# The first block's modulation by VectorE from rows that a matrix product leaves in PSUM, with the preparation of the weights reordered around it

## The edit

The silu column of the first sequence is spread over 128 columns (`c_bc`), and a product with it leaves the first two modulation rows in PSUM, the same on all 128 partitions. VectorE applies them to the first block; GpSimd still modulates the other blocks, from rows read back from DRAM. The modulation matrix is loaded in two parts. The weight pieces and the scaling of the output weights move to other places in the programs of ScalarE and VectorE, the output weights are loaded in two halves in the first two steps, and the first two projections of step 0 stand ahead of the transposes of the decays.

```diff
+        c_bc = xw[:, 0, :]
         pj = [pb(f"pj{i}") for i in range(2)]
...
-            sp.dma_start(cs_t[:, :, :], c_t).then_inc(s["mod_in_loaded"], 16)
-            sp.dma_start(wm.rearrange("p (k n) -> p k n", k=KH), w_mod.rearrange("(k p) n -> p k n", p=P)
-                         ).then_inc(s["mod_in_loaded"], 16)
+            sp.dma_start(cs_t[:, :, :], c_t).then_inc(s["c_loaded"], 16)
+
+            def load_wm(cols, done):
+                sp.dma_start(wm.rearrange("p (k n) -> p k n", k=KH)[:, :, cols],
+                             w_mod.rearrange("(k p) n -> p k n", p=P)[:, :, cols]).then_inc(done, 16)
+
+            load_wm(slice(0, T), s["wm_loaded0"])
             sp.dma_start(xt[:, :, :], x[0:T, :].rearrange("(c p) n -> p c n", p=P)).then_inc(s["x_loaded"], 16)
...
+            load_wm(slice(T, MOD), s["wm_loaded1"])
...
-            sp.dma_start(w_o[:, :, :], w_out.rearrange("(t p) n -> p t n", p=P)).then_inc(s["wo_loaded"], 16)
+
+            def load_wo(half):
+                cut = slice(half * YT // 2, (half + 1) * YT // 2)
+                sp.dma_start(w_o[:, cut, :], w_out.rearrange("(t p) n -> p t n", p=P)[:, cut, :]
+                             ).then_inc(s[f"wo_loaded{half}"], 16)
...
-
-            load_x(1)
...
                 if at.st == 0 and exists(b, j, 0):
                     sp.wait_ge(s["bc_ready"], 2 * at.i + 2)
                     sp.dma_start(cc[0:NS, at.q, :], cc[NS:P, at.q, :]).then_inc(s["c_moved"], 16)
+                if isinstance(b, int) and b == 0 and k < 2:
+                    if k == 0:
+                        load_x(1)
+                    load_wo(k)
...
             norm_power(0)
-            modulate(0, 0, 0)
-            modulate(0, 0, 1)
             rms_power(0)
...
-            act.wait_ge(s["mod_in_loaded"], 16 * 2)
+            act.wait_ge(s["c_loaded"], 16)
             act.activation(cs_t[:, :, :], cs_t[:, :, :], ACT.Silu).then_inc(s["c_silu"], 1)
...
-            for n in range(WT // 2):
+            def head_weights(n):
                 act.wait_ge(w_loaded[n % len(stages)], 16 * (n // len(stages) + 1))
                 for kk in range(KH):
                     act.activation(w_hi[:, kk, n * 2 * P:(n + 1) * 2 * P], stages[n % len(stages)][:, kk, :], ACT.Copy,
                                    scale=ln1_c[:, kk:kk + 1]).then_inc(s["w_head"], 1)
+
+            def scale_wo(half):
+                act.wait_ge(s[f"wo_loaded{half}"], 16)
+                for t in range(half * YT // 2, (half + 1) * YT // 2):
+                    act.activation(w_o[:, t, :], w_o[:, t, :], ACT.Copy, scale=mn_c[:, t:t + 1]).then_inc(s["wo_ready"], 1)
...
             squares(0)
+            head_weights(0)
             scale_h(0)
-
-            act.wait_ge(s["wo_loaded"], 16)
-            for t in range(YT):
-                act.activation(w_o[:, t, :], w_o[:, t, :], ACT.Copy, scale=mn_c[:, t:t + 1]).then_inc(s["wo_ready"], 1)
+            for n in range(1, 11):
+                head_weights(n)
...
             softplus_parts(0)
+            head_weights(11)
+            head_weights(12)
             decay_exp(0)
...
+                if first_run and k == 0:
+                    for n in range(13, WT // 2):
+                        head_weights(n)
                 if new and at.st == 0:
                     start_bc(at.i)
...
                 if new and at.st == 0:
                     finish_bc(at.i, at.q)
+                if first_run and k in (1, 2):
+                    scale_wo(k - 1)
...
-            token_norm_a(0)
-            token_norm_b(0)
-            dve.wait_ge(s["consts"], 5)
-            for c in range(NC):
-                dve.tensor_copy(inj[:, c * CH:(c + 1) * CH], ident[:, :]).then_inc(s["inj_set"], 1)
...
-            take_mod(0, mm)
-            dve.wait_ge(s["mod_fix"], 1)
-            add_one(1)
-            take_mod(1, misc)
-            take_mod(2, yp)
-            dve.wait_ge(s["mod_fix"], 4)
-            add_one(4)
...
-            for n in range(WT // 2):
+            def rest_of_mod():
+                dve.wait_ge(s["mod_fix"], 4)
+                add_one(4)
+                for n, o in enumerate((2, 5)):
...
+                    dve.scalar_tensor_tensor(g, sgn, -1.0, mag, ALU.add, ALU.mult).then_inc(s["mod_fix"], 1)
+
+            def split_weights(n):
                 for kk in range(KH):
                     dve.wait_ge(s["w_head"], KH * n + kk + 1)
                     dve.scalar_tensor_tensor(w_lo[:, kk, n * 2 * P:(n + 1) * 2 * P], stages[n % len(stages)][:, kk, :],
                                              ln1_c[:, kk:kk + 1], w_hi[:, kk, n * 2 * P:(n + 1) * 2 * P].bitcast(F32),
                                              ALU.mult, ALU.subtract).then_inc(s["w_ready"], 1)
+
+            def first_modulate():
+                def row(n):
+                    return pj[0][:, n * HID:(n + 1) * HID].unsqueeze(1).broadcast_to([P, NC, HID])
+
+                dve.wait_ge(s["row_ready"], 1)
+                dve.wait_ge(s["xn_done"], 4)
+                dve.scalar_tensor_tensor(xt[:, :, :], row(1), 1.0, xt[:, :, :], ALU.add, ALU.mult).then_inc(s["h_done"], 1)
+                dve.wait_ge(s["h_done"], 1)
+                dve.tensor_tensor(xt[:, :, :], row(0), xt[:, :, :], ALU.add).then_inc(s["h_done"], 1)
+
+            dve.wait_ge(s["c_silu"], 1)
+            for kk in range(KH):
+                dve.tensor_copy(c_bc[:, kk * P:(kk + 1) * P], cs_t[:, kk, 0:1].broadcast_to([P, P])).then_inc(s["c_spread"], 1)
+            token_norm_a(0)
+            token_norm_b(0)
+            first_modulate()
+            take_mod(0, mm)
+            dve.wait_ge(s["mod_fix"], 1)
+            add_one(1)
+            dve.wait_ge(s["consts"], 5)
+            for c in range(NC):
+                dve.tensor_copy(inj[:, c * CH:(c + 1) * CH], ident[:, :]).then_inc(s["inj_set"], 1)
+            take_mod(1, misc)
+            take_mod(2, yp)
+            split_weights(0)
             token_ms(0)
+            for n in range(1, 5):
+                split_weights(n)
...
             split_tokens(0, 0, 0)
             split_tokens(0, 0, 1)
+            rest_of_mod()
+            for n in range(5, 8):
+                split_weights(n)
             time_step_input(0)
+            for n in range(8, 13):
+                split_weights(n)
             time_steps(0, 0)
...
+                        dve.wait_ge(s["w_ready"], WT)
...
                     conv_bc(at.i, at.q, batch)
+                if isinstance(b, int) and b == 0 and k == 0:
+                    for n in range(13, WT // 2):
+                        split_weights(n)
...
             pe.wait_ge(s["c_silu"], 1)
             for n, bank in enumerate((mm, misc, yp)):
+                pe.wait_ge(s["wm_loaded1" if n else "wm_loaded0"], 16)
+                if n == 0:
+                    pe.wait_ge(s["c_spread"], KH)
+                    for kk in range(KH):
+                        last = pe.matmul(pj[0][:, :], c_bc[:, kk * P:(kk + 1) * P], wm[:, kk * MOD:kk * MOD + T],
+                                         start=(kk == 0), stop=(kk == KH - 1))
+                    last.then_inc(s["row_ready"], 1)
                 for kk in range(KH):
                     last = pe.matmul(bank[0:BATCH, :], cs_t[:, kk, :], wm[:, kk * MOD + n * T:kk * MOD + (n + 1) * T],
                                      start=(kk == 0), stop=(kk == KH - 1))
...
             project_dt(0, 0, KH)
+            for n in range(2):
+                project(pj[n], 0, 2 + n, 2 * KH).then_inc(s["pj_ready"], 1)
             transpose_decays(0)
...
-                if new:
+                if new and not (first_run and k == 0):
                     project_tile(0)
...
-                if new:
+                if new and not (first_run and k == 0):
                     project_tile(1)
```

## The computation

```python
mod = (_silu(L0_c) @ L0_wmod).reshape(L0_c.shape[0], 6, 1, -1)
sa, ca, ga, sb, cb, gb = (mod[:, n] for n in range(6))
ga = (2 * (ga >= 0) - 1) * jnp.maximum(jnp.abs(ga), 0.25)
gb = (2 * (gb >= 0) - 1) * jnp.maximum(jnp.abs(gb), 0.25)
h = _layernorm(x) * (1 + ca) + sa
x = x + ga * mamba_and_mlp(h)     # rmsnorm, in_proj, conv, scan, gate, rmsnorm, out_proj, + h, gated MLP
h = _layernorm(x) * (1 + cb) + sb
x = x + gb * (ternary(h) @ (ternary(weight) + rram_variation).T)
```

## Baseline

| what | before |
|---|---|
| time, median of 3 runs | 1556.52 us (1555.73 to 1557.33) |
| time of the profiled execution | 1557.46 us |
| its span | 1555.7 us |
| TensorE busy with products | 1389.7 us, 89% |
| VectorE busy | 1193.7 us, 77% |
| ScalarE busy | 818.9 us, 53% |
| GpSimd busy | 961.5 us, 62% |
| mean granted TensorE clock | 0.956 |

### Profiler output for the unedited kernel

The page is one execution under the profiler, slowest core; times in us unless marked ns, Lnnn a source line. Parts: engine busy times, 40 slices in busy tenths (PEclk is TensorE's granted clock), DMA queues, the critical chain, the costliest instruction groups (busy, mean ns, idle before and its releaser), DMA issues. The chain is left out here.

```text
span 1555.7 us, 30794 instructions
## 1 busy us (share of the span) xinstructions
PE 1389.7 (89%) x10236; PEld 1121.4 (72%) x10236; DVE 1193.7 (77%) x2378; ACT 818.9 (53%) x2063; POOL 961.5 (62%) x701
## 2 busy tenths in 40 slices
PE   2579999999999999999999999999994799999994
PEld 0457777777777777777777777777773588888884
DVE  5488889879888997988999889888881565555552
ACT  4546655665565565566656556665652533333320
POOL 5059668857876885786689668867875123333322
PEclk7689999999999999999999999999998799999997
DMA  7223323323433342324333333423332301111110
GB/s 236 84 87 105 116 89 109 121 89 99 125 116 89 96 128 78 115 83 144 100 99 122 96 89 109 123 85 99 109 96 64 133 28 55 61 54 61 54 34 27
DMA packets 82780, 148.10 MB, mean 95 GB/s; under 512 B 9400, under 2 KB 47032, under 8 KB 82624
## 3 DMA queue, kind: packets, MB, share of 16 engines
q1 hardware_dynamic: 82624, 146.17, 30.3%
HBM read 131.44 MB, written 13.66 MB: 93 GB/s over the span
## 5 line engine op out<-in xcount | busy, mean ns | idle before, releaser
L370 POOL TENSOR_TENSOR dec<-dec,g_s 128x512 f32<-128x512 f32 x256 | 322.3, 1280 | 278.4 <-DVE w_end L738 191.0
L526 ACT ACTIVATE xw<-xdt,w_end 128x64 f32<-128x64 f32 x1024 | 257.8, 336 | 157.6 <-DVE w_end L738 153.3
L735 DVE TENSOR_TENSOR_SCAN dec<-a_bc,inj 128x512 f32<-128x512 f32 x256 | 297.4, 1202 | 18.7 <-issue 6.9
L649 DVE SCALAR_TENSOR_TENSOR xc<-pj,cw,xc 128x509 f32<-128x509 f32 (+2 forms) x384 | 262.0, 738 | 0.0
L861 PE MATMUL pj<-h_hi,w_hi 128*128 128x512 f32 x512 | 225.6, 441 | 20.5 <-DVE xc L649 20.5
L1003 PE MATMUL oa<-w_o,yb 128*128 128x256 f32 x1024 | 232.7, 380 | 0.0
L1003 PEld LDWEIGHTS oa<-w_o,yb 128*128 128x128 f32 x1024 | 192.6, 190 | 27.3 <-issue 0.2
L861 PE MATMUL pj<-h_hi,w_lo 128*128 128x512 f32 x512 | 207.2, 405 | 0.0
L861 PE MATMUL pj<-h_lo,w_hi 128*128 128x512 f32 x512 | 206.6, 404 | 0.0
L385 POOL TENSOR_TENSOR yb<-yb,xc 128x512 f32<-128x512 f32 x128 | 163.5, 1277 | 4.6 <-DVE xc L745 4.5
L395 POOL TENSOR_TENSOR acc<-acc,sq 128x512 f32<-128x512 f32 x120 | 155.0, 1292 | 10.6 <-POOL acc L395 7.1
(11 more groups left out here) (193 smaller groups left out, 2669.6 us busy)
## 6 DMA issues: line engine op xcount, KB each, us to landing
a_bc<-decay_scratch SPq DMA_DIRECT2D x128, 512.0 KB, 3.6
p_bc<-product_scratch SPq DMA_DIRECT2D x128, 256.0 KB, 4.0
dec<-w_in SPq DMA_DIRECT2D x17, 256.0 KB, 4.3
xt<-x SPq DMA_DIRECT2D x8, 512.0 KB, 4.9
h_scratch<-xt SPq DMA_DIRECT2D x8, 512.0 KB, 5.3
o_scratch<-o_acc SPq DMA_DIRECT2D x8, 512.0 KB, 5.4
x<-o_scratch SPq DMA_DIRECT2D x8, 512.0 KB, 3.8
hb<-h_scratch SPq DMA_DIRECT2D x8, 512.0 KB, 4.7
```

The lines of the kernel that those rows point to most:

```text
L370: pool.tensor_tensor(d, d, g_s[:, m.q, :], ALU.mult).then_inc(s["m_done"], 1)
L526: last = act.activation(xw[:, c, h * HD:(h + 1) * HD], xdt[:, m.buf, c, h * HD:(h + 1) * HD], ACT.Copy, scale=w_end[:, m.buf, c, h:h + 1])
L649: dve.scalar_tensor_tensor(dst[:, off:T], bank[0:rows, 0:T - off], cw[0:rows, ch, k:k + 1], dst[:, off:T], ALU.mult, ALU.add).then_inc(ste ...
L735: dve.tensor_tensor_scan(dec[:, m.buf, h, :], a_bc[:, h, :], inj[:, :], 0.0, ALU.mult, ALU.add).then_inc(s["scan_done"], 1)
```

## A guess before measuring

One serial chain was taken to bound the kernel where the change acts, TensorE being nearly idle until the first projection. The sum was 1556.5 - 15.5 + 0.5 = 1541.5 us, 8 in 10 between 1537 and 1548.

## Measured

The edit saved 1.2% of the run time.

| what | before | after |
|---|---|---|
| time, median of 4 runs | 1556.12 us (1555.29 to 1557.33) | 1535.88 us (1534.16 to 1542.85) |
| profiled execution; its span | 1557.46 us; 1555.7 us | 1537.21 us; 1535.4 us |

The change made the kernel faster: the ratio is 0.9877, 95% interval 0.9856 to 0.9899. The difference of the medians is 20.24 us, that of the two spans 20.3 us.

A forecast was written before the change was run, and what follows sets the result against it.

The forecast's parts named there:

- The step that put the transposes of the decays near 44.5 us, 15.5 us earlier: Preparation up to the decays' transposes: VectorE's early modulation gains some 22 us, held-up work gives back about 3 and 3.
- Splits 1 to 4: VectorE's weight splits, following ScalarE's scaled copies, were to hold up the first block's token splits by about 3 us.
- splits 8 to 12 and two copies: VectorE's weight splits and two ScalarE copies in the preparation were to hold up the time steps by about 3 us.
- the step's own terms: Before the decays' transposes: some 22 us gained by the earlier block, about 3 us lost at token splits, 3 at time steps.
- The step that put 0.5 us of cost on everything behind the transposes: Behind the decays' transposes: little is lost, 0.5 us added in the sum; later steps repeat at an unchanged pace.
- Two projections done ahead: First two projections of step 0, moved ahead of the decays' transposes, were to spare waits of 1 to 2 us.
- the forecast's other two terms: Behind the transposes: eight splits of 3.2 us against a 2.49 us wait, and about 1 us for output weights' second piece.
- the eight splits in the first step: VectorE's eight remaining weight splits, 3.2 us, were mostly to fill its 2.49 us wait for the scores.
- the second piece of the output weights: ScalarE's output-weight scaling becomes two pieces of 3.2 us; the first fits a 3.22 us wait, the second costs about 1 us.
- the shift reaches the end unchanged: Steps after the first repeat at an unchanged pace, so the 15.5 us gain less 0.5 was to reach the kernel's end.
- TensorE is nearly idle until the first projection: Start of the kernel: one serial chain was taken as the bound, with TensorE nearly idle until the first projection.
- The slower case that was feared: VectorE's two modulating operations stretched by 13 us each, a loss of about 10, giving 1567 us; chance of slower 0.02.

## Afterwards

### Why the prediction was right in its direction and too small

The main cause of the outcome is that the first block's chain starts earlier and is let through: the block is modulated at 13.82 us instead of 37.60, and squares, token split and time steps no longer stand behind all 17 weight pieces in the programs of ScalarE and VectorE. Neither part does it alone. With VectorE's modulation put into the old order the block was ready at 16.23 us, but ScalarE squared it only at 34.35, behind its weight copies, and the kernel took 1552.75 us, ratio 0.9971 to the kernel before. With the new order and GpSimd's modulation it took 1548.43 us, ratio 0.9943. Together they give 0.9877. At a mark behind the preparation, VectorE's first scans of the fourth step, the two parts are 3.1 and 7.9 us ahead of the kernel before, 11.0 in sum, and the whole change 19.3: 8 us appear only when both are there.

That GpSimd's first operation was stretched by VectorE's splits, as the prediction suspected from their overlap, is shown: with one wait added to the kernel before, so that no split ran beside it, it took 2.34 us instead of 15.26. That wait held back loads and ScalarE's copies too, but in the kernel before ScalarE stood idle for the operation's first 3.35 us, and loads at 363 GB/s did not keep it from ending once the splits were done. It ended there at 35.17 us, 2.19 us after the last split ended at 32.98, so it looks like a normal operation that began to run when the splits were done. The Trainium skill, "SBUF — State Buffer", section "Who interferes with whom", says that a VectorE instruction with two SBUF inputs contends with a GpSimd instruction that reads SBUF, and that the loser fully blocks. The splits have two such inputs, and the trace agrees: 34 splits in a row kept GpSimd out for about 13 us, so the block lasted over the whole run of them and not over a single one. That same wait brought the kernel before nothing at the fourth step, however (scans at 108.15 us instead of 108.07), since the copies and the squares then waited for the later splits. The contention was real, and removing it by holding the splits back was worth nothing at that mark; its single execution, 1555.05 us, against 1555.97 to 1558.55 for the kernel before, does not settle a smaller gain.

The forecast of 1541.5 us had the mechanism and the direction right, and sizes in its sum were wrong. It was 5.6 us too long, and its range began at 1537, above the measured 1535.88; two of the four executions, 1537.21 and 1542.85, lie inside it. Of the 5.6 us, 0.4 is the starting value; the gain was put at 15.0 us and measured as 20.2. Two steps were mis-sized.

- **The step that put the transposes of the decays near 44.5 us, 15.5 us earlier.** They start at 42.31, 17.7 us earlier. The block was put near 15 us and is ready at 13.82: the normalisation starts at 6.61 us instead of 9.02, behind a shorter load, and an operation of 1,024 elements takes 1.22 us where 1.4 was estimated. Splits 1 to 4 hold up the token split by 2.4 us (3 said), splits 8 to 12 and two copies the time steps by 2.0 (3 said). One term was missing: from the modulated block to its transposes 1.8 us more pass than before (6.72 against 4.92), since the mean squares now stand behind other work of VectorE, the first weight split among it. Besides, the step's own terms, 22 us less 3 and 3, make 16 and not 15.5.
- **The step that put 0.5 us of cost on everything behind the transposes.** It is a gain of 1.7 us at the fourth step. Two projections done ahead were to spare waits of 1 to 2 us and spare 2.5: with them put back behind the transposes, the convolution, the copy of the scores and the scans of the fourth step came 2.5 us later. With the forecast's other two terms, 3.2 less 2.49 us for the eight splits in the first step and 1 us for the second piece of the output weights, its 0.5 leaves about 1.2 us for the projections. The second piece has no visible cost: VectorE's wait for ScalarE in that step is 0.71 us in both kernels. The eight splits cost more than said, 1.2 us: they take 3.25, and the wait for the scores gives back 2.05. From the copy of the scores to the fourth step another 0.4 us is gained.

That the shift reaches the end unchanged held nearly: it is 19.3 us at the fourth step and 20.1 at the start of the second phase, and wanders between 17.8 and 21.1 on the way. What moves it, and with it the last microsecond, is open; runs of the changed kernel differ by more than that among themselves (1534.16 to 1542.85). That TensorE is nearly idle until the first projection says too much, as it is busy for 15.4 of the first 60 us, but no term of the sum rested on it.

The slower case that was feared, VectorE's new operations stretched as GpSimd's had been, did not come: they took 1.23 and 1.22 us. GpSimd ran nothing beside them (idle from 10 to 15 us), so this does not show what they would take next to a GpSimd operation.

### What to carry to other kernels

In a preparation that runs once, read each engine's program order, not only the slow operation: an operation that is ready early gains nothing while bulk work stands ahead of its reader, and removing a contention by putting bulk work off gained nothing where that work then ended later by as much. Make the short chain pass first, and put the bulk pieces into the waits that it leaves, in the amounts that the next step needs. When summing such a change, write down a sign and a size for every term, the small ones as well: 2.2 us came from the terms in front of the transposes and 2.2 from those behind them, out of a difference of 5.6 between the forecast and the result.

### What the runs showed of the hardware that was not expected

The way of a small row through DRAM took twice as long when it was sent earlier. Stored at 15.34 us in the kernel before, it reached GpSimd after 4.57 us; stored at 12.06 us in the kernel with the new order and GpSimd's modulation, after 8.95 us. There the read could be issued only 5.38 us after the store (1.44 us before), and from 11 to 16.5 us the transfers moved 331 to 398 GB/s, with weight loads issued just ahead. In the changed kernel the store went out at 14.76 us, the loads ran until about 16.3, and the read was issued at 17.25, 2.49 us after the store. With VectorE's modulation in the old order the store went out at 17.93 us, when the loads had ended (2 GB/s in the two microseconds ahead of it), and the read followed after 1.44 us. That the store queued behind the loads fits all four, but was not isolated.
